# Attention scores, masks and values in tiles of 64 rows by 64 columns

### What is the reference?

```python
h = jnp.maximum(_layernorm(x, axis=-1), 0.0)
adj = jnp.maximum(adjacency_matrix, jnp.eye(n))
keys = jnp.einsum('nj,hjk->hnk', h, Wks)
queries = jnp.einsum('nj,hjk->hnk', h, Wqs)
values = jnp.einsum('nj,hjk->hnk', h, Wvs)
atts = jnp.einsum('hqk,hmk->hqm', queries, keys) / key_dim ** 0.5
atts = jax.nn.softmax(atts - 1e+16 * (1.0 - adj)[None, :, :], axis=-1)
x = x + jnp.einsum('hqm,hmk,hko->qo', atts, values, Wo)
```

### What was edited?

Each step's scores, the mask product of an own step, and the values product are issued as tiles of 64 rows by 64 columns in place of 64 by 128 (scores) and 128 by 64 (mask, values). The values product thus has four parts per step: key rows 0 to 63 go to one bank, rows 64 to 127 to the bank that held the denominators; after a pair ACT copies one, DVE the other, and DVE adds them. The denominators take a place in the ring of score buffers and are copied by ACT to SBUF. The mask for the product is now a bfloat16 tile "missing" that DVE makes for every own step of every pair (before: the mask bytes were flipped in place, once per block). The mask product comes in two halves, one right behind the scores and one between the values of the two steps before. Own steps stay 9 per pair, but differ between pairs. The factor 64 of the own steps moves from the values and the sum into the exponential's bias. Query tiles are held in two buffers instead of four.

```diff
-OWN = (5, 9, 11, 15, 19, 21, 25, 29, 31)
-SHARED = [k for k in range(N // P) if k not in OWN]
+OWN = ((5, 9, 11, 15, 19, 21, 25, 29, 31),
+       (6, 8, 10, 14, 18, 20, 24, 28, 30),
+       (6, 8, 10, 14, 18, 20, 24, 28, 30),
+       (5, 9, 11, 15, 19, 21, 25, 29, 31))
+OWN_STEPS = [r * NT + kt for r in range(PAIRS) for kt in OWN[r]]
+SHARED_STEPS = [k for k in range(PAIRS * NT) if k not in OWN_STEPS]
+OWN_PAIR, SHARED_PAIR = len(OWN[0]), NT - len(OWN[0])
...
-        FLIP = (0, 2, 9, 17)
-        JOIN, SUM_UP, INVERT, DIVIDE, HIGH, LOW = 1, 3, (6, 8, 10, 13), 14, 16, 17
...
+        LEAD = 4
+        COPY, JOIN, BOTH, SUM_UP, INVERT, DIVIDE, HIGH, LOW = 1, 1, 2, 4, (6, 8, 10, 13), 14, 16, 17
         after = {20: (0, 1), 27: (2, 3)}
         ring = []
         for k in range(STEPS):
             ring.append(("scores", k))
             for r in after.get(k, ()):
                 ring.append(("output", r))
+            if k % NT == SUM_UP:
+                ring.append(("sums", (k // NT - 1) % PAIRS))
+                if k // NT % 2 == 0:
+                    ring.append(("nothing", None))
         TOGETHER = 2
         assert len(ring) % SB == 0 and len(ring) % TOGETHER == 0
+        assert all(ring.index(("scores", k)) % TOGETHER == TOGETHER - 1 for k in OWN_STEPS)
...
-            def copy_attention(qb, r, first=False):
+            def copy_upper(qb, r, first=False):
                 if r == 0 and not first:
                     act.wait_ge(wo_done, TB * qb)
                 act.wait_ge(pv_done, PB + STEPS * qb + (r + 1) * NT)
                 nc.scalar.copy(ot[:, r, :], bank[6]).then_inc(o_copied, 1)
 
+            def copy_denominators(qb, r, src):
+
+                if r == 0:
+                    for q in range(PAIRS):
+                        act.wait_ge(q_out[q], 16 * (NB + 1))
+                act.wait_ge(den_done, 1 + PAIRS * qb + r + 1)
+                act.wait_ge(ot_done, 1 + PAIRS * qb + r)
+                nc.scalar.copy(rden, src).then_inc(den_copied, 1)
+
             def attention_high(qb, r):
 
                 act.wait_ge(divided, PAIRS * qb + r + 1)
-                nc.scalar.copy(ot_pair[:, r, 0, :], bank[7]).then_inc(ot_high, 1)
+                nc.scalar.copy(ot_pair[:, r, 0, :], rden).then_inc(ot_high, 1)
...
+            def lower(r):
+
+                return own_prob[own_place(r * NT + OWN[r][-1]) % OB][:, 0, :]
+
+            def copy_lower(qb, r):
+
+                dve.wait_ge(pv_done, PB + STEPS * qb + (r + 1) * NT)
+                nc.vector.tensor_copy(lower(r), bank[7]).then_inc(lower_copied, 1)
+
+            def both_halves(qb, r):
+                dve.wait_ge(lower_copied, 1 + PAIRS * qb + r + 1)
+                dve.wait_ge(o_copied, 1 + PAIRS * qb + r + 1)
+                nc.vector.tensor_tensor(ot[:, r, :], ot[:, r, :], lower(r), ALU.add).then_inc(o_whole, 1)
+
+            def make_missing(qb, k, first):
+
+                place = own_place(k)
+                if place >= 2 or not first:
+                    dve.wait_ge(s_ready, STEPS * (qb + 1) + own_step(place - 2) + 1)
+                nc.vector.tensor_scalar(missing[:, place % 2, :, :], mask[:, :, k % NT, :], -1.0 / EDGE_BYTE, 1.0,
+                                        ALU.mult, ALU.add).then_inc(missing_made, 1)
 
             def add_own(qb, k, sc):
 
                 pair = PAIRS * qb + k // NT
-                if k % NT == OWN[0]:
+                if own_place(k) % OWN_PAIR == 0:
                     dve.wait_ge(den_done, pair + 1)
-                    nc.vector.tensor_scalar(own_sum, sc, float(EDGE_BYTE), None, ALU.mult).then_inc(p_masked, 1)
+                    nc.vector.tensor_copy(own_sum, sc).then_inc(p_masked, 1)
                 else:
-                    dve.wait_ge(p_masked, STEPS * (qb + 1) + own_tile(own_place(k) - 1) + 1)
-                    nc.vector.scalar_tensor_tensor(out=own_sum, in0=sc, scalar=float(EDGE_BYTE), in1=own_sum,
-                                                   op0=ALU.mult, op1=ALU.add).then_inc(p_masked, 1)
+                    dve.wait_ge(p_masked, STEPS * (qb + 1) + own_step(own_place(k) - 1) + 1)
+                    nc.vector.tensor_tensor(own_sum, sc, own_sum, ALU.add).then_inc(p_masked, 1)
...
-                part_of = bank[7][:, j * P:(j + 1) * P]
+                    dve.wait_ge(den_copied, PAIRS * qb + r + 1)
+                part_of = rden[:, j * P:(j + 1) * P]
                 nc.vector.reciprocal(part_of, part_of).then_inc(rden_done, 1)
 
             def divide(qb, r):
 
                 dve.wait_ge(rden_done, TB * (PAIRS * qb + r + 1))
-                dve.wait_ge(o_copied, 1 + PAIRS * qb + r + 1)
-                nc.vector.tensor_tensor(bank[7], ot[:, r, :], bank[7], ALU.mult).then_inc(divided, 1)
+                dve.wait_ge(o_whole, PAIRS * qb + r + 1)
+                nc.vector.tensor_tensor(rden, ot[:, r, :], rden, ALU.mult).then_inc(divided, 1)
...
                     pe.wait_ge(q_in[r], 16 * (qb + 1))
+                if k in OWN_STEPS:
+                    pe.wait_ge(missing_made, len(OWN_STEPS) * qb + own_place(k) + 1)
+                settled(pe)
                 for n, (ks, s) in enumerate(((0, 0), (0, 1), (1, 0))):
                     for e in range(2):
                         rows = slice(e * HD, (e + 1) * HD)
-                        last = nc.tensor.matmul(score[buf][:, e, :], keys[rows, ks, r, kt * P:(kt + 1) * P],
-                                                qs[r][rows, s, :], start=n == 0, stop=n == 2 and kt not in OWN)
-                if kt not in OWN:
+                        for f in range(2):
+                            cols = slice(f * HD, (f + 1) * HD)
+                            last = nc.tensor.matmul(score[buf][cols, e, :], keys[rows, ks, r, kt * P + f * HD:kt * P + (f + 1) * HD],
+                                                    qs[r % 2][rows, s, :], start=n == 0, stop=n == 2 and k not in OWN_STEPS)
+                if k in OWN_STEPS:
+                    last = block_out(k, buf, 0)
+                    last.then_inc(own_scored, 1)
+                else:
                     last.then_inc(s_ready, 1)
 
-            def block_out(qb, k, buf):
-
-                r, kt = k // NT, k % NT
-                if r == 0:
-                    pe.wait_ge(flipped, len(OWN) * qb + OWN.index(kt) + 1)
-                    settled(pe)
-                for e in range(2):
-                    for f in range(2):
-                        cols = slice(f * HD, (f + 1) * HD)
-                        last = nc.tensor.matmul(score[buf][cols, e, :], blocker[:, cols], mask_float[:, :, kt, :], start=False, stop=True)
-                last.then_inc(s_ready, 1)
+            def block_out(k, buf, turn):
+
+
+                for f in range(2):
+                    rows, e = slice(f * HD, (f + 1) * HD), f ^ turn
+                    last = nc.tensor.matmul(score[buf][rows, e, :], blocker[rows, rows], missing[rows, own_place(k) % 2, :, :],
+                                            start=False, stop=True)
+                return last
+
+            def block_out_reverse(qb, k, buf):
+                pe.wait_ge(own_scored, len(OWN_STEPS) * qb + own_place(k) + 1)
+                settled(pe)
+                block_out(k, buf, 1).then_inc(s_ready, 1)
 
             def output(qb, r, buf):
                 pe.wait_ge(ot_done, 1 + PAIRS * (qb + 1))
                 last.then_inc(wo_done, 1)
 
             def values(qb, k):
+
                 r, kt = k // NT, k % NT
                 if kt == 0:
                     pe.wait_ge(o_copied, PAIRS * qb + r + 1)
-                if kt in OWN:
+                    pe.wait_ge(lower_copied, PAIRS * qb + r + 1)
+                if k in OWN_STEPS:
                     place = own_place(k)
-                    pe.wait_ge(own_exp, len(OWN) * PAIRS * qb + place + 1)
+                    pe.wait_ge(own_exp, len(OWN_STEPS) * qb + place + 1)
                     p = own_prob[place % OB]
                 else:
                     pe.wait_ge(p_masked, STEPS * (qb + 1) + k + 1)
                     p = prob[:, shared_place(k) % PB, :, :]
-                for e in range(2):
-                    last = nc.tensor.matmul(bank[6][e * HD:(e + 1) * HD, :],
-                                            nodes[:, kt, (2 * r + e) * HD:(2 * r + e + 1) * HD],
-                                            p[:, e, :], start=kt == 0, stop=kt == NT - 1)
+                settled(pe)
+                for f in range(2):
+                    rows = slice(f * HD, (f + 1) * HD)
+                    for e in range(2):
+                        last = nc.tensor.matmul(bank[6 + f][e * HD:(e + 1) * HD, :],
+                                                nodes[rows, kt, (2 * r + e) * HD:(2 * r + e + 1) * HD],
+                                                p[rows, e, :], start=kt == 0, stop=kt == NT - 1)
                 last.then_inc(pv_done, 1)
 
-            def denominators(qb, r):
-                pe.wait_ge(ot_done, PAIRS * qb + r + 1)
```

(93 more changed lines are left out.)

62 lines of the change are left out of this document (38 added, 24 removed).

### Where does the old version spend its time?

The page is one execution under the profiler, slowest core; times in us unless marked ns, Lnnn a source line. Parts: engine busy times, 40 slices in busy tenths (PEclk is TensorE's granted clock), DMA queues, the critical chain, the costliest instruction groups (busy, mean ns, idle before and its releaser), DMA issues.

```text
span 3015.7 us, 51891 instructions
## 1 busy us (share of the span) xinstructions
PE 2873.2 (95%) x17712; PEld 1092.1 (36%) x17728; DVE 1967.7 (65%) x2226; ACT 1826.2 (61%) x1728; POOL 1745.4 (58%) x796
## 2 busy tenths in 40 slices
PE   7869999998999899999999999999999999999998
PEld 3435555554444323333323323323323332332332
DVE  7873333333444477777777777787776877787676
ACT  2442222222222378768868877886876886887785
POOL 0200000000222389879968978887987997898786
PEclk9989999999999899999999999999999999999999
DMA  7225555552000100100010010010010001001000
GB/s 212 87 82 199 187 202 185 193 200 95 29 31 36 60 4 8 39 25 5 29 40 5 18 40 11 8 40 25 5 44 25 5 26 37 11 12 37 26 1 22
DMA packets 95144, 176.63 MB, mean 59 GB/s; under 512 B 27728, under 2 KB 44112, under 8 KB 93904
## 3 DMA queue, kind: packets, MB, share of 16 engines
q1 hardware_dynamic: 94928, 173.83, 16.9%
HBM read 127.14 MB, written 46.66 MB: 58 GB/s over the span
## 4 chain that ended last, share of the span: by engine, by line
PE 83%; DVE 6%; issue 5%; POOL 2%; ACT 2%; DMA 1%; SPq 0%; DVEq 0%; ACTq 0%; POOLq 0%
PE bank L1259 26%; PE score L1223 20%; PE score L1130 15%; PE score L1187 6%; PE score L1237 5%; PE score L1175 3%; PE score L1243 3%; DVE work L1040 2%; POOL work L504 2%; ACT score L673 1%; PE score L1096 1%; PE bank L1111 1%; PE bank L1268 1%; PE score L1111 1%; DVE wide L980 1%
## 5 line engine op out<-in xcount | busy, mean ns | idle before, releaser
L504 POOL TENSOR_TENSOR work<-work 128x1024 f32<-128x1024 f32 x672 | 1583.5, 2356 | 192.7 <-DVE work L1040 146.0
L673 ACT ACTIVATE score<-score,small 128x1024 f32<-128x1024 f32 x1024 | 1185.5, 1174 | 322.7 <-PE score L1223 302.8
L1040 DVE TENSOR_TENSOR work<-score,wide 128x1024 f32<-128x1024 f32 x736 | 883.7, 1220 | 157.8 <-ACT score L673 128.5
L1223 PE MATMUL score<-wide 64*128 64x512 f16 x6144 | 760.5, 378 | 52.2 <-DVE work L1040 45.2
L1259 PE MATMUL bank<-work,nodes 128*64 128x512 f32 x2944 | 736.5, 604 | 11.1 <-DVE work L1040 11.0
L486 POOL TENSOR_TENSOR wide<-wide 128x512 bf16 (+1 forms) x64 | 66.4, 1039 | 782.2 <-issue 588.8
L1223 PEld LDWEIGHTS score<-wide 64*128 64x128 f16 x6144 | 254.5, 94 | 719.0 <-issue 233.7
L1130 PE MATMUL score<-wide,work 128*128 128x512 f16 x2048 | 490.6, 380 | 22.8 <-issue 15.1
L990 DVE SCALAR_TENSOR_TENSOR work<-score,work 128x1024 f32<-128x1024 f32 x256 | 313.2, 1223 | 218.8 <-ACT score L673 218.7
L672 ACT ACTIVATE wide<-score,small 128x1024 f32<-128x1024 f32 x288 | 346.7, 1204 | 103.4 <-PE score L1237 82.3
L1259 PE MATMUL bank<-wide,nodes 128*64 128x512 f32 x1152 | 297.0, 594 | 0.0
(11 more groups left out here) (114 smaller groups left out, 1785.9 us busy)
## 6 DMA issues: line engine op xcount, KB each, us to landing
work<-in_adj_dram SPq DMA_DIRECT2D x128, 512.0 KB, 6.0
adjt_dram<-work SPq DMA_DIRECT2D x32, 512.0 KB, 2.7
wide<-adjt_dram SPq DMA_DIRECT2D x32, 512.0 KB, 3.4
nodes<-in_x_dram SPq DMA_DIRECT2D x8, 1024.0 KB, 13.4
work<-in_x_dram SPq DMA_DIRECT2D x32, 256.0 KB, 2.7
x_dram<-nodes SPq DMA_DIRECT2D x32, 256.0 KB, 2.0
q_dram<-wide SPq DMA_DIRECT2D x32, 256.0 KB, 2.0
wide<-q_dram SPq DMA_DIRECT2D x32, 256.0 KB, 2.8
```

The source lines that it names most:

```text
L504: nc.gpsimd.tensor_tensor(pool_sum, pool_sum, prob[:, shared_place(k) % PB, :, :], ALU.add).then_inc(pool_added, 1)
L673: nc.scalar.activation(sc, sc, ACT.Exp, bias=neg_shift, scale=alpha).then_inc(s_exp, 1)
L1040: nc.vector.tensor_tensor(prob[:, place % PB, :, :].rearrange("p h (t n) -> p h t n", t=TB), score[at % SB][:, :, :].rearrange("p h (t n) ...
L1223: last = nc.tensor.matmul(score[buf][:, e, :], keys[rows, ks, r, kt * P:(kt + 1) * P], qs[r][rows, s, :], start=n == 0, stop=n == 2 and kt ...
```

### How long did it take before?

| what | number |
|---|---|
| time, median of 3 runs | 3018.15 us (3018.14 to 3018.78) |
| the profiled execution: its time, its span | 3017.46 us, 3015.7 us |
| mean granted TensorE clock | 0.984 of full speed |
| busy share of the span: PE, PEld (weight loads), DVE, ACT, POOL | 95%, 36%, 65%, 61%, 58% |
| chain of waits that ended last | PE 83%, DVE 6%, issue 5%, POOL 2%, ACT 2% |
| chain by line: values L1259, scores L1223, mask product L1237 | 26%, 20%, 5% |

### Did it help?

New time over old: 1.1096, so slower.

The changed kernel takes 3348.99 us (median of 4 runs, 3347.19 to 3351.73), the kernel before 3018.14 us beside it. The ratio is 1.1096, with a 95% interval from 1.1082 to 1.1109: 11% slower, 331 us. The profiled execution spans 3346.4 us.

The account below looks back on a forecast made before the run. TensorE was taken to set the pace in the attention, with POOL, ACT and DVE close behind. About 57 us per pair of heads, 2 us less, 32 times, gave some 68 us less: 2950 us, range 2885 to 3045.

Parts of the forecast that it names:

- the small tiles' gain: Attention on TensorE: without turns between tile shapes, 512 double steps give back about 140 us if TensorE alone counted.
- about 0.28 us of every two steps: Attention on TensorE: time per two steps put down to turns between 64 by 128 and 128 by 64 tiles.
- four small products run abreast: Attention on TensorE: four products of half the size run side by side, leaving the passes as they are.
- about 50: DVE's load in us per pair of heads, with 9 new mask tiles and a copy and an addition per pair.
- about 57 us per pair of heads: Attention time expected per pair because not all waits can be hidden: 2 us less, 32 times, some 68 us.
- TensorE's own 54: TensorE's need in us per pair of heads after the change, against about 59 before.
- The way to the other side: Attention: how the change could end slower, through TensorE's small tiles or DVE's added work; slower had chance 0.21.
- DVE's added work could hold the score buffers until nothing is left of the gain: Attention's score buffers: second way to lose, cancelling the gain; no chance of its own, slower overall 0.21.
- tiles that don't run abreast or aren't issued fast enough: TensorE in attention: strongest way to lose, 0.1 us more per step over 1024 steps, about 3120 us; slower overall 0.21.

### Why was the prediction wrong?

**The size of the small tiles' gain held where TensorE was alone.** It was said that about 0.28 us of every two steps goes to turns between tiles of 64 by 128 and 128 by 64, and that four small products run abreast. With the mask product put in front of the values, two shared steps took 3.01 us instead of 3.27, a gain of 0.26; with the old tiles put back into that kernel they took 3.27 again. "TensorEngine Tiling (Array Packing)" of the Trainium skill says under "Key Properties" that a change of tiling mode drains the engine; the trace agrees as far as it goes, with those 0.26 us, and doesn't show the drain itself. Not foreseen was that an own step loses more than it gains: its mask product comes in two halves, the second of which waits for the first, and takes 0.72 us instead of 0.46, so that two steps with one own step took 3.79 against 3.67 us.

**The step that failed: DVE's load was put at "about 50" us per pair of heads and treated as something TensorE would run beside.** By the means of the kernel after it is 59: 23 multiplications of 1.211, 9 sums of 1.22, 9 mask tiles of 1.025, 4 reciprocals of 0.940, and 7.6 for the rest. The mask tiles are the term that was most mis-sized. With the lengths of the kernel before, all but these tiles comes to 47.6 us, so "about 50" leaves some 0.3 us for each (an estimate; the prediction states no length). They take 0.409 us when POOL's additions are left out, but 1.65 when they start while one is under way, because they end 0.27 us behind it. Division, subtraction and addition of the halves are held up too: they took 2.05, 1.16 and 1.78 us on the mean, where 0.69 is their length without the wait.

The trace of the kernel before already had such an instruction. DVE's flip of the mask bytes, also within SBUF, took 228 ns in the middle case and 2375 at most (durations: minimum, median, maximum):

```profile
L980 DVE TENSOR_SCALAR wide<-wide x72: 213/228/2375, 1021.6 to 2777.3; 128x256 uint16<-128x256 uint16 x72
```

**This is the main cause: most DVE instructions that the change added within SBUF or moved there wait for the POOL addition under way, and the mask multiplications that free TensorE's score buffers stand in order behind them.** With 21 of 22 POOL additions left out and all of DVE's instructions kept the kernel took 3161 us instead of 3349, which gives back 188 of the 331 us lost. With the mask tiles alone left out and POOL kept it took 3199, 150 us less. The two overlap and can't be added. "SBUF — State Buffer" of the Trainium skill, section "SBUF: two separate sides", states that DVE and GpSimd hold a shared pair of ports exclusively for a whole instruction, for a DVE instruction in a two-port mode or one with two SBUF inputs. The lengths measured here agree, 2.05 us against 0.69 for the division with two SBUF inputs; that the mask tile, which has one, runs in a two-port mode is not shown. The mask multiplication reads scores from PSUM and took 1.21 us with and without an addition beside it (431 and 305 cases).

**The second step that failed: about 57 us per pair of heads, 3 more than TensorE's own 54, were to cover all waits.** Measured are 72.2 us, the mean of the four pairs, and 61.7 before. With the POOL additions left out DVE's load is 51.7 us, nearly as forecast, and a pair still takes 66.2. So the right load alone would not have given the right time. A score buffer is used again three places on, and the second scores of a double step (the two steps that TensorE takes together) need the buffer of the first of the one before. That chain is scores (0.84 us), exponential (1.18) and multiplication (1.21), 3.23 us. To it come three hand-overs, in the trace 0.04, 0.12 and 0.24 us in the median from the end of one to the start of the next where that one had waited, 3.63 us in all. At 3.01 us for two steps the buffer is wanted again 3.01 plus 0.65 for the first scores, 3.66 us, after it was taken; before it was 3.27 plus 0.66, 3.93. The small tiles used up the slack and DVE's new instructions were put on the chain without any. The same mask tiles added to the kernel before cost 57 us, not 150: there part of the wait is absorbed. That the missing slack makes the difference is argued from these lengths, not isolated by a run.

**TensorE's clock takes a part that was not foreseen.** In the kernel after the granted clock falls to 1.2 GHz for 3.4 us 32 times in the attention, each time after TensorE had sat idle for 2 to 3 us:

```profile
1905.72 1.43 PE L1330 MATMUL bank<-wide,nodes 64*64 64x512 f32 x8
1910.17 2.72 PE L1284 MATMUL score<-wide 64*64 64x512 f16 x24 [3.03 <-DVE work L1036]
```

The 24 score matmuls take 2.72 us there; in the run with the mask product in front the same 24 took 1.49 at 2.4 GHz. In all the clock is low for 204 us of the span, 95 in the kernel before and 95 again without the POOL additions. By an estimate, half of the additional 109 us, so at most 54 of the 331 us, is work done at half speed; it follows from the waits and is part of the 188 us that came back.

**The way to the other side was named but taken too lightly.** "DVE's added work could hold the score buffers until nothing is left of the gain" was the second of two, bounded by the gain; the first, tiles that don't run abreast or aren't issued fast enough, did not come about in double steps that nothing held. The order of the mask product was no main cause either: in front of the values, 18 us less. With old tiles, the mask product in front and all the rest of the change the kernel took 3300 us, so 282 us are in what was built around the tiles.

**What stays open.** With mask tiles and the joining of the halves gone and the old tiles back, 74 us remain. The division from SBUF, 2.3 us instead of 0.69 and followed by 2.1 us more in half of the pairs, may account for 34 of them; the denominators' place in the ring was not taken out by itself. What the order of the mask product costs once the mask tiles are gone was not isolated either. Nor was it settled why the small tiles lose 31 and 41 us in two comparisons with the old. The clock is a likely part: it was low for 40 and 50 us more with the small tiles, worth at most 20 and 25 us.

### What carries over to other kernels?

Before an instruction is added to or moved on DVE, see where its operands lie and whether POOL adds all the time. If all lie in SBUF, look in the trace at the longest of its kind, not only at the mean; here such instructions took their length plus the rest of a POOL instruction, 1.65 instead of 0.43 us, though the reciprocals didn't, and those that read PSUM kept their length. A sum of busy times says whether an engine could keep up, not whether a buffer comes free in time; follow the chain of one buffer from use to use and put nothing in front of its last link. A gain on TensorE's turns (0.26 of 3.27 us here) is only worth what the buffers' chain leaves of it.

### What was not expected of the hardware?

- A DVE instruction of 128x512 from uint8 to bfloat16 within SBUF takes 0.36 to 0.42 us without POOL's additions and up to 2.57 beside them; the float32 ones with both inputs in SBUF end 0.55 us behind the addition that they meet, the mask tiles 0.27.
- POOL waits in turn. Its additions took 2.34 to 2.38 us in the kernel before and up to 2.79 after; 85 of the 86 that took over 2.5 us started while a mask tile, a division, a subtraction or an addition of the halves was under way on DVE.
- Reciprocals (128x128, float32) took 0.94 us from SBUF, 77 of 128 of them with a POOL addition under way, and 0.95 from PSUM before: this form does not wait.
- Twice the matmuls and weight loads in 64 by 64 tiles took no more of TensorE where it ran free: 24 score matmuls and 16 for the values in 3.01 us, 80 instructions with the loads.
- The granted clock in the stretch from 1800 to 2200 us was 0.97 in the kernel after, with TensorE busy 332 us, and 1.00 before with 392; without the POOL additions it was 0.99 with 357.
